# First half routed two passes earlier, the second half's statistics inside routing's block, first rows fetched ahead of the shared weights

## The chip, the cores and the metric

The kernel runs on one core of a Trainium2 chip. The metric is the time of one execution on the device in microseconds, given as the median of several runs. Five engines work side by side, each with its own queue of instructions: TensorE (PE in the profile; its weight loads are PEld), VectorE (DVE), ScalarE (ACT), GpSimd (POOL) and SyncE (SP, which here only issues DMAs). They wait for each other by semaphores.

## The reference

A transformer layer with conditioning, on 4 sequences of 1024 tokens with 128 features. `mod` holds six rows of 128 per sequence; `ga` and `gb` are pushed away from zero.

```python
sa, ca, ga, sb, cb, gb = (mod[:, i] for i in range(6))
h = layernorm(x) * (1 + ca) + sa
x = x + ga * causal_attention(h, w_q, w_k, w_v, w_o)    # 16 heads of 64
h = layernorm(x) * (1 + cb) + sb
scores = softmax(h @ router_w.T + router_bias)          # 32 experts
top 4 experts per token, their scores normalised to sum 1
y = sum over the 4 of score * down[e] @ (silu(gate[e] @ h) * (up[e] @ h))
y = y + silu(h @ sgate_w.T) * (h @ sup_w.T) @ sdown_w.T # shared expert, 512 wide
x = x + gb * y
```

Everything is float32 in and out.

## The kernel before, in words

The program is a chain of blocks; at the end of a block all engines meet. The blocks are attention, `layernorm_stats`, `routing` and `experts`.

**Attention** runs over the 4 sequences (batches) and, in each, over 8 pairs of heads. One pair of heads of one batch is a *pass*, numbered `it = b * 8 + r`, 0 to 31; pass 32 only closes the last batch. A pass has 12 units (`STEPS`): 4 key blocks for the first 512 queries (`ch` 0) and 8 for the second (`ch` 1). In unit i TensorE computes scores for unit i (`scores_t`), row maxima of the following pass (`scores`), and the product with the values for unit i-2 (`values`). Between these it projects the next pass's queries and keys (units 0, 1, 3, 4) and finishes the pass before: sums over lanes, the spread of their inverses, the output projection. All of these share one PSUM tile, `ps_p`, in an order written out by hand. ScalarE takes the exponentials, GpSimd masks the units on the diagonal (`affine_select`, line 486; units 0 to 3 and 8 to 11), VectorE takes maxima and adds the exponentials up (`add_weights`, line 1223, ten sums per pass). `values` of a diagonal unit waits for GpSimd's mask, and so does VectorE's sum. Passes of odd number also project values; the pass with r = 6 turns the next batch's rows; the pass with r = 8 closes a batch (`finish`).

Tokens are handled in two halves after attention: batches 0 and 1, and batches 2 and 3. The first half's way to its experts is threaded into the later passes of attention, at places set by constants on line 45:

```python
STATS_PASS, ROOT_PASS, LOGIT_PASSES, ROUTE_PASS = 17, 18, (20, 26), 27
SCATTER_AT = (ROUTE_PASS + 2) * STEPS + 9
```

Pass 17 takes mean and variance, pass 18 the square root (and turns the router's weights), passes 20 and 26 normalise a batch (`h2_step`), turn it and compute its router logits, and passes 27 to 31 run the 59 steps of `Part.route` (top 4, counting tokens per expert, a place for each token's row). From unit `SCATTER_AT` on GpSimd issues 64 indirect DMAs (`scatter`, line 473), which put the first half's rows into DRAM in the order of experts: three in a unit without a mask, two in the others, behind the mask. The rows themselves stand in `h2`; its second half, `h`, is also the place for the normalised rows of the next attention batch and, in `finish`, for a product.

**layernorm_stats** (lines 284 to 325) is a block of its own for the second half's mean, variance and square root. VectorE takes batch 3 whole, ScalarE squares batch 2.

**routing** fetches the expert weights (SyncE), turns them (TensorE, 8 experts between batches), copies them out of PSUM (ScalarE, `keep_weights`, two copies per expert), and does for batches 2 and 3 what the passes did for the first half: VectorE normalises (`normalise`), TensorE turns rows and computes logits, VectorE runs the 59 steps.

**experts** takes the sorted rows in blocks of 128 of one expert. SyncE loads four blocks at a time (`load`, line 1613), ahead of these, the first two parts of the shared expert's weights (`fetch_shared`, line 1607). GpSimd scatters the second half meanwhile, then gathers results; the shared expert and the sum of all follow the blocks.

Of the kernel before, what the change touches and what calls it, by code (L numbers as in the profile page):

```python
# [5 lines left out]
ALU = mybir.AluOpType  # L6
ACT = mybir.ActivationFunctionType
AX = mybir.AxisListType
# [36 lines left out]
STATS_PASS, ROOT_PASS, LOGIT_PASSES, ROUTE_PASS = 17, 18, (20, 26), 27  # L45
# [49 lines left out]
def adaln(nc, x, w_q, w_k, w_v, w_o, router_w, router_bias, gate_w, up_w, down_w, sgate_w, sup_w, sdown_w,  # L95
# [3 lines left out]
    with ExitStack() as whole:  # L99
# [21 lines left out]
        layernorm_stats(nc, sem, "ln2", xs, mean[1], rstd[1], (slice(PT, PT + TILES), slice(PT + TILES, ALL)))  # L121
# [162 lines left out]
def layernorm_stats(nc, sem, name, xs, mean, rstd, halves):  # L284


    first, second = halves
    HALF = first.stop - first.start
    both = slice(first.start, second.stop)
    with ExitStack() as ctx:  # L290
        def sb(what, shape):
            return ctx.enter_context(nc.sbuf_tensor(f"{name}_{what}", shape, F32))

        mid, var, neg_mean = sb("mid", [P, 2 * HALF, D]), sb("var", [P, ALL]), sb("neg_mean", [P, HALF])
        mean_done, squares_done, var_done, root_done, steps = [
            sem(f"{name}_{what}") for what in ("mean_done", "squares_done", "var_done", "root_done", "steps")]
        with nc.Block() as block:
            @block.vector
            def _(dve):
                step = Steps(dve, steps)  # L300
                for ts in (second, first):
                    step(nc.vector.tensor_reduce(mean[:, ts], xs[:, ts, :], AX.X, ALU.add))
                    if ts == second:
                        nc.vector.tensor_scalar(neg_mean[:], mean[:, ts], -1.0 / D, None, ALU.mult).then_inc(mean_done, 1)
                        dve.wait_ge(mean_done, 1)
                    step(nc.vector.tensor_scalar(mean[:, ts], mean[:, ts], 1.0 / D, None, ALU.mult))
                part = mid[:, 0:HALF, :]
                step(nc.vector.tensor_tensor(part, xs[:, first, :],
                                             mean[:, first].unsqueeze(2).to_broadcast([P, HALF, D]), ALU.subtract))
                step(nc.vector.tensor_tensor(part, part, part, ALU.mult))  # L310
                step(nc.vector.tensor_reduce(var[:, first], part, AX.X, ALU.add))
                dve.wait_ge(squares_done, HALF)
                nc.vector.tensor_scalar(var[:, both], var[:, both], 1.0 / D, EPS, ALU.mult, ALU.add).then_inc(var_done, 1)
                dve.wait_ge(root_done, 1)
                nc.vector.reciprocal(rstd[:, both], var[:, both])

            @block.scalar
            def _(act):
                act.wait_ge(mean_done, 1)
                for t in range(HALF):  # L320
                    at = second.start + t
                    nc.scalar.activation(mid[:, HALF + t, :], xs[:, at, :], ACT.Square, bias=neg_mean[:, t:t + 1],
                                         accum_out=var[:, at:at + 1]).then_inc(squares_done, 1)
                act.wait_ge(var_done, 1)
                nc.scalar.activation(var[:, both], var[:, both], ACT.Sqrt).then_inc(root_done, 1)
# [1655 lines left out]
```

## Time and profile before

| | us |
|---|---|
| median of 3 runs | 1625.13 (1623.23 to 1625.74) |
| the profiled execution | 1623.1 |
| its span, first to last instruction | 1621.4 |

| engine | busy us | share of the span |
|---|---|---|
| PE | 1478.0 | 91% |
| PEld | 853.8 | 53% |
| DVE | 1179.8 | 73% |
| ACT | 695.0 | 43% |
| POOL | 375.3 | 23% |

The profile's page cuts the span in 40 equal slices of 40.5 us. A digit is the busy share in tenths (9 is 90% or more), and PEclk the granted TensorE clock in tenths of full speed:

```profile
PE   5999999999999999999999999999986529999995
DVE  7867787877777787877778776888753656555788
POOL 1101000101010000001001010100585017557574
PEclk8999999999999999999999999999986669999998
```

Attention fills the slices up to about 1259 us, the statistics and routing the next two, the experts the rest. In the rows further below, a row of the timeline begins with its start and its duration in us, then engine, line of the code, operation, output<-input, the shapes and the count; in brackets stands how long the engine was idle before it and who released it. A row of waits gives engine, line, what was waited for, then the total in us, the number of waits and the longest.

### The profile page before, as it was taken

The page shows a single profiled execution, that of the slowest core. Times are in us where ns is not written, and L with a number is a line of the kernel's source. Part 1 is how long each engine was busy: PE and PEld are TensorE (multiplying, and loading weights), DVE is VectorE, ACT ScalarE, POOL GpSimd, SP SyncE. Part 2 cuts the span into 40 slices and gives each one's busy share as a digit, 9 for nine tenths or more (in the row PEclk, how much of TensorE's full clock was granted, in tenths as well). Part 3 has the DMA queues.
Part 4 walks back from the last instruction along what each step waited for, and adds up shares of the span by engine and source line. Part 5 has one row for each costly group of instructions (what it writes and reads, how often), then busy time and mean ns, then how long its engine had stood idle before and what let it go on. Part 6 is the DMA issues. An engine that isn't in the chain of part 4 may idle for free. (4 is left out here: it accounts for less than half of the span.)

```text
span 1621.4 us, 27400 instructions
## 1 busy us (share of the span) xinstructions
PE 1478.0 (91%) x9278; PEld 853.8 (53%) x9281; DVE 1179.8 (73%) x2223; ACT 695.0 (43%) x1207; POOL 375.3 (23%) x543
## 2 busy tenths in 40 slices
PE   5999999999999999999999999999986529999995
PEld 3454545455554545455554545444432419778783
DVE  7867787877777787877778776888753656555788
ACT  4654444444444444454444444444431524334221
POOL 1101000101010000001001010100585017557574
PEclk8999999999999999999999999999986669999998
DMA  9100000000000000000000000000011426667322
GB/s 355 72 1 2 2 2 2 2 2 2 2 1 2 1 2 1 2 2 2 2 2 2 2 2 2 2 2 2 28 43 37 125 86 184 176 164 191 107 54 81
DMA packets 111834, 70.79 MB, mean 44 GB/s; under 512 B 32672, under 2 KB 103904, under 8 KB 111712
## 3 DMA queue, kind: packets, MB, share of 16 engines
q1 hardware_dynamic: 103376, 51.98, 11.1%
q0 software_dynamic: 8192, 16.79, 3.7%
q8 instruction: 76, 1.25, 0.3%
q10 hardware_dynamic: 144, 0.39, 0.1%
q14 instruction: 46, 0.38, 0.1%
HBM read 32.70 MB, written 35.65 MB: 42 GB/s over the span
## 5 line engine op out<-in xcount | busy, mean ns | idle before, releaser
L1153 DVE TENSOR_REDUCE part_max<-ps_mx 128x2 f32<-128x256 f32 (+1 forms) x379 | 362.9, 958 | 190.0 <-PE ps_mx L587 119.5
L913 ACT ACTIVATE probs_t<-ps_st 128x1024 f32<-128x1024 f32 (+3 forms) x384 | 311.8, 812 | 419.4 <-PE ps_st L567 373.9
L486 POOL TENSOR_SCALAR_AFFINE_SELECT probs_t<-probs_t 128x256 f32<-128x256 f32 x256 | 113.6, 444 | 1037.3 <-ACT probs_t L913 1037.0
L612 PE MATMUL ps_o<-probs_t,v_two 128*64 128x512 f32 (+3 forms) x1536 | 335.5, 515 | 8.6 <-POOL probs_t L486 8.5
L1223 DVE TENSOR_TENSOR sums<-sums,probs_t 128x1024 f32<-128x1024 f32 (+3 forms) x256 | 218.3, 853 | 38.8 <-POOL probs_t L486 25.8
L567 PE MATMUL ps_st<-q_hi,k_hi 64*128 64x512 f32 (+2 forms) x768 | 174.8, 452 | 1.4 <-DVE part_max L1153 1.4
L567 PEld LDWEIGHTS ps_st<-q_hi,k_hi 64*128 64x128 f32 x768 | 72.0, 184 | 192.6 <-issue 158.8
L612 PEld LDWEIGHTS ps_o<-probs_t,v_two 128*64 128x64 f32 x1536 | 79.3, 136 | 153.2 <-issue 105.5
L583 PE MATMUL ps_mx<-k_hi,q_hi 64*128 64x256 f32 (+1 forms) x758 | 137.2, 358 | 16.7 <-DVE part_max L1153 13.0
L1659 POOL DMA_INDIRECT fetched<-sorted_y,slot x128 | 122.5, 957 | 71.8 <-issue 38.1
L567 PE MATMUL ps_st<-q_lo,k_hi 64*128 64x512 f32 (+2 forms) x768 | 134.4, 346 | 0.0
L567 PE MATMUL ps_st<-q_hi,k_lo 64*128 64x512 f32 (+2 forms) x768 | 134.3, 346 | 0.0
L567 PE MATMUL ps_st<-shift,ones_r 64*128 64x512 f32 (+2 forms) x768 | 134.3, 346 | 0.0
L1733 PE MATMUL ps_b<-gate_up,x_t 128*128 x384 | 101.3, 387 | 0.3 <-ACT x_t L1793 0.2
L583 PEld LDWEIGHTS ps_mx<-k_hi,q_hi 64*128 64x128 f32 x758 | 72.1, 186 | 38.8 <-DVE part_max L1153 27.3
L1927 DVE COPY hid_t<-ps_d 128x256 f32<-128x256 f32 x96 | 40.7, 424 | 66.5 <-PE ps_d L1741 64.8
L1649 POOL DMA_INDIRECT sorted_h<-h_second,slot x64 | 61.4, 960 | 77.8 <-POOLq L1424 58.6
L632 PE MATMUL ps_p<-ot,wot 128*128 128x512 f32 x128 | 73.9, 660 | 4.8 <-DVE ot L1191 3.4
L567 PEld LDWEIGHTS ps_st<-shift,ones_r 64*128 64x128 f32 x768 | 73.2, 186 | 8.6
L567 PEld LDWEIGHTS ps_st<-q_hi,k_lo 64*128 64x128 f32 x768 | 73.0, 186 | 8.4
L473 POOL DMA_INDIRECT sorted_h<-h_first,slot x64 | 70.5, 1101 | 17.2 <-issue 16.6
L1223 DVE TENSOR_TENSOR sums<-probs_t 128x768 f32<-128x768 f32 x64 | 74.3, 1161 | 0.0
(308 smaller groups left out, 2396.9 us busy)
## 6 DMA issues: line engine op xcount, KB each, us to landing
sorted_h<-h_first SPq DMA_DIRECT2D x24, 512.0 KB, 6.3
rows<-sorted_h SPq DMA_DIRECT2D x48, 256.0 KB
sorted_y<-y_rows SPq DMA_DIRECT2D x48, 256.0 KB, 2.5
xs<-in_L_attn_x_BSE SPq DMA_DIRECT2D x4, 512.0 KB, 9.7
inv_row<-inv_parts SPq DMA_DIRECT2D x128, 4.0 KB
raw<-in_L_ffn_gate_w SPq DMA_DIRECT2D x8, 256.0 KB, 3.4
raw<-in_L_ffn_up_w SPq DMA_DIRECT2D x8, 256.0 KB, 3.7
raw<-in_L_ffn_down_w SPq DMA_DIRECT2D x8, 256.0 KB, 4.2
```

The costliest lines, as they stand in the source:

```text
L473: nc.gpsimd.indirect_dma_start(sorted_h[0], bass.IndirectOffsetOnAxis(ap=slot[:, t, j:j + 1], axis=0), h2[:, t, :], None).then_inc(scatter ...
L486: nc.gpsimd.affine_select(out=d, in_=d, compare_op=ALU.is_ge, fill=0.0, base=0, pattern=[[0, 2], [1, P]], channel_multiplier=-1).then_inc( ...
L567: last = mm(ps_st[:, u % 2, hd, off:BANK], keys[rows], queries[rows], start=n == 0, stop=n == len(terms) - 1)
L583: last = mm(banks[:, hd, 0:width], queries[rows], keys[rows], start=k == 0, stop=k == len(terms) - 1)
L612: last = mm(ps_o[cols, off:BANK], v_two[:, p // 2 % 2, kb, p % 2, cols], probs_t[:, u % RING, hd, off:BANK], start=(kb == 0), stop=(kb == ...
L632: mm(ps_p[:], wot[:, p, :], ot[:, ch, :], start=True, stop=True).then_inc(op_full, 1)
L913: nc.scalar.activation(probs_t[:, u % RING, :, off:BANK], ps_st[:, u % 2, :, off:BANK], ACT.Exp).then_inc(exp_done, 1)
L1153: nc.vector.tensor_reduce(part_max[:, :, m], banks[:, :, 0:n], AX.X, ALU.max, negate=True).then_inc(max_done, 1)
L1223: nc.vector.tensor_tensor(total[:, :, off:BANK], before[:, :, off:BANK], slot[:, :, off:BANK], ALU.add).then_inc(added, 1)
L1649: nc.gpsimd.indirect_dma_start(sorted_h[1], bass.IndirectOffsetOnAxis(ap=slot[:, PT + t, j:j + 1], axis=0), h[1][:, t, :], None).then_inc( ...
L1659: nc.gpsimd.indirect_dma_start(fetched[:, t, j, :], None, sorted_y[g], bass.IndirectOffsetOnAxis(ap=slot[:, g * PT + t, j:j + 1], axis=0)) ...
L1733: last = mm(ps_b[:, k % 2, r * 2 * H:(r + 1) * 2 * H], x_t[:, k % 2, r, :], gate_up[:, expert(four, k, r), :].rearrange("p a c -> p (a c)" ...
```

## The change

Four things change.

1. Constants: the router's weights are turned in pass 2, the first half's logits are computed in passes 18 and 20, and its routing runs in passes 25 to 29. The scatters begin in unit 9 of pass 27, and every unit issues two. One wait is new: the first projection of pass 29 waits for the step that makes the block table.
2. The normalised rows of attention's last batch, and the products of `finish` for the last two batches, stand in `spare` (the tile `part.picked`) instead of `h`, since `h` now holds batch 1's rows from pass 20 on.
3. The block `layernorm_stats` goes. Its instructions stand at the head of routing's ScalarE and VectorE queues. On ScalarE the copies of the first four experts stand between the squares and the square root.
4. In `experts`, the first four loads of sorted rows are issued before the six loads of the shared expert's weights.

```diff
-STATS_PASS, ROOT_PASS, LOGIT_PASSES, ROUTE_PASS = 17, 18, (20, 26), 27
+ROUTER_PASS, STATS_PASS, ROOT_PASS, LOGIT_PASSES, ROUTE_PASS = 2, 17, 18, (18, 20), 25
...
-        layernorm_stats(nc, sem, "ln2", xs, mean[1], rstd[1], (slice(PT, PT + TILES), slice(PT + TILES, ALL)))
...
-        closed = part.picked[:].rearrange("p k t e -> p k (t e)")
+        spare = part.picked[:].rearrange("p k t e -> p (k t e)").rearrange("p (t d) -> p t d", t=TILES)
...
                         if it * STEPS + u >= SCATTER_AT:
-                            scatter(2 if kb >= CT * ch else 3)
+                            scatter(2)
...
-                            if it - 1 == ROOT_PASS:
+                            if it - 1 == ROUTER_PASS:
                                 wait(wot_copied, 3)
...
+                            if it - 4 == ROUTE_PASS:
+                                wait(part.steps, Part.PAIRED)
                             project(it + 1, (r + 1) % PAIRS, 0, ps_p[:])
...
-                            turn_h(0, ps_p)
+                            turn_h(0, ps_p, h if b + 1 < B - 1 else spare)
...
-                    each = [P, TILES, D]
+                    each, to = [P, TILES, D], h if b < B - 1 else spare
...
-                        wait(x_added, (B - 1) * CH * b)
+                        wait(x_added, 2 * CH * b)
...
-                    part = (h[:, ch * CT:(ch + 1) * CT, :] if b < B - 1 else
-                            closed[:, ch, :].rearrange("p (t d) -> p t d", t=CT))
+                    part = (h if b < 2 else spare)[:, ch * CT:(ch + 1) * CT, :]
...
+                act.wait_ge(mean_done, 1)
+                for t in range(TILES):
+                    nc.scalar.activation(mid[:, t, :], xs[:, PT + t, :], ACT.Square, bias=neg_mean[:, t:t + 1],
+                                         accum_out=var[:, t:t + 1]).then_inc(squares_done, 1)
+                keep_weights(0)
+                act.wait_ge(var_done, 1)
+                nc.scalar.activation(var[:], var[:], ACT.Sqrt).then_inc(root_done, 1)
                 for n, b in enumerate(ORDER):
                     k = n % 2
                     for i in range(2):
-                        keep_weights(2 * n + i)
+                        if 2 * n + i > 0:
+                            keep_weights(2 * n + i)
...
+                step = Steps(dve, stat_steps)
+                for b in (2, 3):
+                    ts = slice(b * TILES, (b + 1) * TILES)
+                    step(nc.vector.tensor_reduce(mean[:, ts], xs[:, ts, :], AX.X, ALU.add))
+                    if b == 2:
+                        nc.vector.tensor_scalar(neg_mean[:], mean[:, ts], -1.0 / D, None, ALU.mult).then_inc(mean_done, 1)
+                        dve.wait_ge(mean_done, 1)
+                    step(nc.vector.tensor_scalar(mean[:, ts], mean[:, ts], 1.0 / D, None, ALU.mult))
...
+                dve.wait_ge(squares_done, TILES)
+                nc.vector.tensor_scalar(var[:], var[:], 1.0 / D, EPS, ALU.mult, ALU.add).then_inc(var_done, 1)
+                dve.wait_ge(root_done, 1)
+                step(nc.vector.reciprocal(rstd[:, PT:ALL], var[:]))
 
                 normalise(0, 2)
...
-                fetch_shared(0)
-                fetch_shared(1)
-
...
                         load(g, first + k, k)
                         if g > 0:
                             store(g - 1, first + k - BUFS, k)
+                    if g == 0:
+                        fetch_shared(0)
+                        fetch_shared(1)
```

## Rows read from the trace of the kernel before

**Rows 1.** Busy time by windows: stretch, length, busy of each engine, then clock, DMA share, GB/s

```profile
408.63:442.77 34.14, 33.53 (x220) 16.83 (x218) 26.64 (x42) 15.50 (x22) 3.35 (x8) 1.00 0.01 2
1001.82:1040.96 39.14, 37.74 (x244) 19.65 (x242) 31.35 (x48) 16.67 (x24) 3.91 (x8) 1.00 0.02 2
1157.62:1197.91 40.29, 36.54 (x222) 17.78 (x220) 25.84 (x39) 15.49 (x23) 32.11 (x32) 0.92 0.13 42
1197.91:1244.80 46.89, 35.26 (x173) 14.22 (x173) 18.27 (x39) 13.73 (x19) 38.10 (x41) 0.77 0.15 46
1211.79:1224.15 12.36, 12.36 (x68) 5.29 (x70) 7.68 (x16) 5.60 (x6) 9.62 (x10) 1.00 0.17 53
1244.80:1259.10 14.30, 7.18 (x13) 2.72 (x13) 6.00 (x11) 0.00 (x0) 0.96 (x1) 0.50 0.04 10
```

**Rows 2.** Waits in pass 31, 1197.9 to 1245

```profile
PEld ps_o L612 <- POOL probs_t L486: 11.4, 5, 3.5
...
PE ps_o L612 <- POOL probs_t L486: 8.5, 4, 3.3
```

**Rows 3.** Timeline of GpSimd in pass 30

```profile
1168.50 0.43 POOL L486 TENSOR_SCALAR_AFFINE_SELECT probs_t<-probs_t 128x256 f32<-128x256 f32 x1
...
1182.22 0.96 POOL L473 DMA_INDIRECT sorted_h<-h_first,slot  x1 [0.30 <-ACT probs_t L913]
...
1188.25 0.43 POOL L486 TENSOR_SCALAR_AFFINE_SELECT probs_t<-probs_t 128x256 f32<-128x256 f32 x1
1188.84 1.99 POOL L473 DMA_INDIRECT sorted_h<-h_first,slot  x1 [0.17 <-issue]
1191.14 0.96 POOL L473 DMA_INDIRECT sorted_h<-h_first,slot  x1 [0.31 <-issue]
1192.11 0.42 POOL L486 TENSOR_SCALAR_AFFINE_SELECT probs_t<-probs_t 128x256 f32<-128x256 f32 x1
```

**Rows 4.** Timeline of the end of pass 31, and the sum over lanes at full clock

```profile
1224.04 1.08 PE L621 MATMUL ps_p<-sums,ones_c 128*64 128x512 f32 x4
...
1232.82 0.38 ACT L913 ACTIVATE probs_t<-ps_st 128x256 f32<-128x256 f32 x1 [5.53 <-PE ps_st L567]
...
1240.20 0.42 POOL L486 TENSOR_SCALAR_AFFINE_SELECT probs_t<-probs_t 128x256 f32<-128x256 f32 x1
...
1241.29 1.97 PE L621 MATMUL ps_p<-sums,ones_c 128*64 128x512 f32 x4
```

**Rows 5.** Timeline: one output projection in pass 31 and one in the closing stretch

```profile
1221.08 1.12 PE L632 MATMUL ps_p<-ot,wot 128*128 128x512 f32 x2
...
1247.34 2.07 PE L632 MATMUL ps_p<-ot,wot 128*128 128x512 f32 x2 [2.61 <-DVE ot L1191]
```

**Rows 6.** Timeline: the table load of pass 18, then statistics and the head of routing

```profile
706.65 1.28 ACT L1006 ACT_TABLE_LOAD   x1
707.95 0.22 ACT L1006 ACTIVATE var<-var 128x16 f32<-128x16 f32 x1
...
1259.43 1.22 DVE L302 TENSOR_REDUCE mean<-xs 128x8 f32<-128x1024 f32 x1 [0.32 <-PEq L418]
...
1266.78 0.25 DVE L315 RECIPROCAL rstd<-ln_var 128x16 f32<-128x16 f32 x1 [0.28 <-ACT ln_var L325]
...
1267.34 2.14 DVE L1513 TENSOR_SCALAR h_second<-xs,mean,rstd 128x128 f32<-128x128 f32 x8 [0.31 <-PEq L297]
...
1271.91 2.13 DVE L1513 TENSOR_SCALAR h_second<-xs,mean,rstd 128x128 f32<-128x128 f32 x8
...
1277.03 0.27 ACT L1494 COPY down<-ps_w 128x128 f32<-128x128 f32 x1
...
1279.12 0.90 PEld L1467 LDWEIGHTS ps_t<-ident,h_second 128*128 128x128 f32 x8
```

**Rows 7.** Timeline of SyncE's DMA issues at the head of the experts' block

```profile
1326.70 0.35 SPq L1607 DMA_DIRECT2D raw_s<-in_L_ffn_sgate_w  x1
...
1329.47 2.26 SPq L1613 DMA_DIRECT2D rows<-sorted_h  x4
```

More of the change, by code:

```diff
@@ L281, in route @@
         last.then_inc(self.steps, 1)
[L284 to L325, printed above, removed]
@@ L632, in output, with turn_h @@
                     mm(ps_p[:], wot[:, p, :], ot[:, ch, :], start=True, stop=True).then_inc(op_full, 1)
-                def turn_h(ch, dst):
+                def turn_h(ch, dst, rows=h):
                     for t in range(CT):
-                        last = tr(dst[:, t * P:(t + 1) * P], h[:, ch * CT + t, :], ident[:])
+                        last = tr(dst[:, t * P:(t + 1) * P], rows[:, ch * CT + t, :], ident[:])
                     last.then_inc(ht_full, 1)
@@ L805, in one_pass @@
                             project_v((r + 1) % PAIRS, 0)
-                        if i == 10 and it in (ROOT_PASS, *LOGIT_PASSES, ROUTE_PASS + 1, ROUTE_PASS + 3):
+                        if i == 10 and it in (ROUTER_PASS, *LOGIT_PASSES, ROUTE_PASS + 1, ROUTE_PASS + 3):
                             wait(shift_done, it * CH + 3)
-                        if i == 10 and it == ROOT_PASS:
+                        if i == 10 and it == ROUTER_PASS:
                             wait(part.rw_in, 16)
@@ L1014, in one_pass @@
                             sum_out(it, 0)
-                        if it == ROOT_PASS and i == 10:
+                        if it == ROUTER_PASS and i == 10:
                             wait(wot_full, 3)
@@ L1053, in h_step @@
                     ts = bass.ds(b * TILES, TILES)
-                    each = [P, TILES, D]
+                    each, to = [P, TILES, D], h if b < B - 1 else spare
                     a, c, op = ((xs[:, ts, :], mean[0][:, ts].unsqueeze(2).to_broadcast(each), ALU.subtract),
-                                (h[:], rstd[0][:, ts].unsqueeze(2).to_broadcast(each), ALU.mult),
-                                (h[:], row(b, CA, TILES), ALU.mult),
-                                (h[:], row(b, SA, TILES), ALU.add))[n]
+                                (to, rstd[0][:, ts].unsqueeze(2).to_broadcast(each), ALU.mult),
+                                (to, row(b, CA, TILES), ALU.mult),
+                                (to, row(b, SA, TILES), ALU.add))[n]
                     wait(h_steps, (b - 1) * 3 + n)
-                    nc.vector.tensor_tensor(h[:], a, c, op).then_inc(h_steps if n < 3 else h_ready, 1)
+                    nc.vector.tensor_tensor(to, a, c, op).then_inc(h_steps if n < 3 else h_ready, 1)
                 def means2(b):
@@ L1420, in routing @@
         logits_full, loop_steps = sem("logits_full"), sem("h2_steps")
+        mid, var, neg_mean = sb("mid2", [P, PT, D]), sb("var2", [P, PT]), sb("neg_mean2", [P, TILES])
+        mean_done, squares_done, var_done, root_done, stat_steps = [
+            sem(f"ln2_{what}") for what in ("mean_done", "squares_done", "var_done", "root_done", "steps")]
         raw_in, wt_full, wt_done = [sem("raw_in0"), sem("raw_in1")], sem("wt_full"), sem("wt_done")
```

7 lines of the change are left out of this document (6 added, 1 removed).

## Prediction

> **What bounds the kernel now.** I read the page first: TensorE is busy 91% of the span, but its row and the row of granted clock both sag in slices 30 to 33 of 40, about 1190 to 1340 us. Everything that the change touches with weight lies there, so I then cut that stretch by pass (the busy time by windows), asked what the late passes wait for, and followed GpSimd and TensorE in the timeline.
>
> I count a pass from its first exponential to the next pass's. An ordinary even pass takes 34.14 us with TensorE busy for 33.53 of them, so attention is bound by TensorE [rows 1]. A pass with router logits in it takes 39.14, that is 5.00 more. Pass 30 takes 40.29 (6.15 more) and pass 31, which has no following pass to project for and therefore less to do, takes 46.89 at a granted clock of 0.77. The closing stretch after it, 14.30 us, runs at 0.50, the lower of the two levels (1.2 GHz).
>
> Pass 31's waits say why: the weight loads and matmuls of the values stood 11.4 and 8.5 us for the causal selects on GpSimd [rows 2]. GpSimd is late because it issues the first half's scatters between selects: a select, a scatter of 1.99 us, a second of 0.96, and the next select starts 3.86 us after the one before [rows 3].
>
> **Passes 18 to 30.** Three edits have one answer. Logits for batch 0 move from pass 20 to 18, those for batch 1 from 26 to 20, routing from 27 on to 25 on, always between passes of the same parity; pass 26 gives back its 5.00 and pass 18 takes them on top of the square root that it has. Net zero. Turning the router's weights moves from pass 18 to pass 2: one transpose and one copy, nothing that a pass of 34 us shows; taken as 0. Pass 24's and 32's temporary rows go to another tile at the same size: 0. The new wait of pass 29's first projection for the block table stands behind three tiny VectorE operations of pass 28; what queues behind it on TensorE is that projection and all after it. I count it within pass 29's price.
>
> What does not cancel is the scatters. Now six fall in pass 29, most of the others in 30 and 31. After: six at the end of pass 27, 24 each in 28 and 29, ten in 30, always two per unit, where now units without a select get three. Pass 30's loss can be read to the unit. From the select at 1168.50 fourteen scatters run (two, then three in each of four units) before GpSimd reaches the next select at 1188.25, 30.63 us into the pass [rows 3]. The tenth of them ends at 1182.22 + 0.96 = 1183.18. With two per unit the select comes there, 5.07 us earlier. So pass 28 should lose 6.15 - 5.07 = 1.1 us instead of 6.15. Bounds: 0 and 6.15. Pass 29 inherits what GpSimd is behind at the end of pass 28 and also carries the last seven routing steps; bounds 0 and 6.15, and I take 3.0, near the middle. Pass 30 has ten scatters of 25: bounds 0 and 2.5, taken 0.5. Sum 4.6 against 6.15: a gain of 1.55 us, bounds a loss of 8.65 and a gain of 6.15.
>
> Here a rule of the Trainium skill speaks against the change. Row first: the scatter issued beside a VectorE sum of 128x1024 took 1.99 us, one with nothing beside it 0.96 [rows 3]. SBUF — State Buffer, section "SBUF: two separate sides", says that a DMA issued by GpSimd cannot have its descriptors written while VectorE holds the port pair that both share. By that rule every sum of such a pass could hold a scatter, where my sum takes pass 30 as it stands, with the holds that are in it; what it would give is rival (b).
>
> **Passes 31 and 32.** With no scatter left, pass 31 runs at the pace that it has where nothing holds it: from 1211.79 to 1224.15, five units, TensorE is busy for all 12.36 us at clock 1.00 [rows 1], 2.47 us per unit. Eleven units bring the last exponential to 27.2 us after the start. Now it starts at 1232.82, 34.9 after. Then come the exponential (0.38 and some 0.1 of hand-over), the select, the last values and the sum over lanes. Now the last select starts 7.4 us after that exponential, at 1240.20, and the sum over lanes, 1.97 us long, ends at 1243.26, 3.06 later; at the full clock that sum takes 1.08 [rows 4], so I take 2.6 for this piece. The end of the sum falls at 27.2 + 0.5 + 2.6 = 30.3 instead of 45.35: 15.05 us gained. If units kept an ordinary pass's pace, 34.14/12 = 2.85, it would be 11 x 0.38 = 4.1 less: 10.95.
>
> From there to 1259.11 is a chain with DMAs in it, 15.85 us, at the lower clock throughout [rows 1]. Two output projections take 2.07 us there and 1.12 at the full clock [rows 5]: 1.9 us to be had, some 1.5 more from the short matmuls around them. But TensorE stands idle for microseconds at a time in this chain, and pass 31, whose waits reach 3.5 us [rows 2], was granted only 0.77. Bounds 0 and 3.4; I take 1.35. Passes 31 and 32 together: 16.4, bounds 10.95 and 18.45.
>
> **The second half's statistics.** Now they stand by themselves from 1259.43 until routing's first operation at 1267.34: 7.91 us [rows 6]. After, they stand at the head of routing's VectorE queue, while the expert weights are fetched and turned. That would hide all of it, but ScalarE's square root is queued behind the copies of the first four experts. Counted from routing's start these end at 1277.03 + 0.27 - 1267.34 = 9.96; then a table load of 1.28 and the root of 0.22, with 0.04 between: 11.5; the reciprocal 0.25 and hand-overs: 11.85; the first batch of rows takes 1271.91 - 1267.34 = 4.57 to normalise: 16.5 with a hand-over. TensorE wants these rows at 1279.12 - 1267.34 = 11.78 [rows 6]. So what is late next is TensorE, by 4.7; the second batch, another 4.6 later, is there before its turn, since TensorE's turning of eight experts lies between. VectorE's routing chain, which ends this block, is late by the same 4.7. Gain 7.91 - 4.7 = 3.2, bounds 0 and 7.91.
>
> ScalarE: Activation LUTs, section "What ACT_TABLE_LOAD costs", puts a drain of about 1.38 us behind each load. In pass 18 the root starts at 707.95, 0.02 us after the load that began at 706.65 and took 1.28 ended [rows 6], so the rows show none; by the page the gain would be 1.8.
>
> **Rows ahead of the shared weights.** SyncE issues six loads of weights from 1326.70 and the first load of rows at 1329.47 [rows 7]. After, the rows go first: 2.77 us earlier, and TensorE waits for just these rows. The weights are wanted only after all blocks. The scatters were done before the block begins. Bounds 2 and 3.3; taken 2.8. The stages behind start that much earlier as a whole.
>
> **Sum.** 1.55 + 16.4 + 3.2 + 2.8 = 23.95. The profiled execution took 1623.1 us (span 1621.4 and 1.7 around it): 1599.15. The median of the runs shown, 1625.13, lies 2.0 above it: 1601.
>
> **Rivals.** (a) GpSimd is paced out in full passes too. Price: passes 28 and 29 each pay what pass 31 pays now, 11.4 + 8.5 = 19.9 [rows 2], pass 30 its 2.5: 42.3, against gains of 6.15 + 16.4 + 3.2 + 2.8 = 28.55: 13.75 slower, 1639. It decides where two scatters and a select cost GpSimd more than a unit costs TensorE, 2.85: a unit without a select costs it 2 x 1.26 = 2.5, one with, up to 3.86. For it: these lie on both sides. Against: pass 30 had three scatters where it fell behind, and lost only 6.15. (b) Each of a pass's ten sums (one per unit but each half's first) holds a scatter for 1.99 - 0.96 = 1.03 us [rows 3] and nothing absorbs it: passes 28 and 29 lose 10.3 each, 20.6 instead of 4.1, 16.5 later than the sum: 1617.5. For it: the 1.99 of rows 3. Against: pass 30 has such holds too and GpSimd still got through two per unit by 1183.18. (c) More comes: no backlog and the tail at the full clock: 6.15 + 18.45 + 3.2 + 3.3 = 31, 1594; with the root not late, 1589. (d) The scatters are not what holds pass 31, and only routing and the row loads gain: 6.0, 1619. Against: rows 2 names GpSimd.
>
> **Chances.** Forecast, 1595 to 1608, which takes in pass 31 at the ordinary pace (1606.6): 0.62. (b), in full or in part, 1608 to 1618: 0.18. (c): 0.10. (d): 0.03. (a) at its price: 0.05; (a) in part, ending level: 0.02. The range 1592 to 1612 leaves out (a), (d), the upper part of (b) and the lower of (c), 0.2 in all. What this kernel's runs can tell from no change is about 0.2%, 3.3 us. Faster 0.93, same 0.02, slower 0.05.
>
> **What would show it.** Pass 31 near 31 us at clock 1.00 with no wait of values on GpSimd; passes 28 and 29 one to three us above their kind; ScalarE's root behind eight copies and TensorE standing 4 to 5 us for the first rows in routing; the first row load at the head of the experts' block. Passes 28 and 29 ten us or more long, at a lowered clock, would make the prediction wrong, as would a last pass that stays above 40.

## The result and the profile after

The changed kernel takes 1601.93 us (median of 4 runs, 1597.79 to 1602.92). The kernel before, run beside it on the same chip, takes 1624.18 (1622.75 to 1625.74). The ratio is 0.9858, with a 95% interval of [0.9837, 0.9878]: 22 us or 1.4% faster. The forecast was 1601 in a range of 1592 to 1612.

The profiled execution took 1602.42 us with a span of 1600.7; before, 1623.1 and 1621.4. The 20.7 us between the two spans come apart stage by stage, and next to what the prediction gave to each stage they look less neat than the total:

| stage, in the profiled executions | before us | after us | gain | predicted |
|---|---|---|---|---|
| up to the first exponential of pass 18 | 703.23 | 703.77 | -0.54 | 0 |
| passes 18 to 30 | 494.68 | 491.46 | 3.22 | 1.55 |
| pass 31 up to the end of the sum over lanes | 45.35 | 28.67 | 16.68 | 15.05 |
| from there to the end of attention's work | 15.85 | 15.59 | 0.26 | 1.35 |
| statistics and routing, to the experts' first issue | 67.27 | 68.88 | -1.61 | 3.2 |
| from there to TensorE's first rows | 5.95 | 2.84 | 3.11 | 2.8 |
| the rest | 288.72 | 289.16 | -0.44 | 0 |

The stages sum to 20.68 (a hand-over of 0.01 left aside), against 23.95. The forecast then added 2.0, by which the profiled execution of before lay under its median. Of the execution of after it would have expected 1599.15, and that took 3.3 more; 1601 meets the median of after because that one lies 0.5 below its profiled execution, not 2.0 above.

Busy time by windows of the kernel after: pass 10 (an ordinary even one), passes 28, 29 and 30, pass 31, and the closing stretch. Columns as in [rows 1].

```profile
409.16:443.30 34.14, 33.53 (x220) 16.84 (x218) 26.64 (x42) 15.48 (x22) 3.35 (x8) 1.00 0.01 2
1086.45:1121.15 34.70, 34.05 (x220) 16.82 (x218) 25.35 (x38) 15.47 (x22) 27.86 (x28) 1.00 0.13 41
1121.15:1160.86 39.71, 37.98 (x244) 20.23 (x244) 28.96 (x56) 17.82 (x26) 33.07 (x35) 1.00 0.14 43
1160.86:1195.23 34.37, 33.56 (x220) 16.87 (x218) 27.02 (x43) 15.47 (x22) 16.22 (x21) 1.00 0.09 27
1195.23:1225.60 30.37, 27.98 (x173) 12.33 (x171) 16.03 (x26) 13.71 (x19) 3.38 (x8) 1.00 0.02 2
1225.60:1239.49 13.89, 7.17 (x13) 2.72 (x13) 6.01 (x11) 0.00 (x0) 0.00 (x0) 0.56 0.02 1
```

Beside [rows 1], GpSimd's 32 and 38 us in passes 30 and 31 have shrunk to 16 and 3, the passes are 6 and 16.5 us shorter, and their clock is back at 1.00. Passes 28 and 29 carry GpSimd's work now, and TensorE stays busy beside it. The closing stretch is nearly as it was (13.89 us for 14.30, at a clock of 0.56).

TensorE's waits in pass 31 and the closing stretch, all that there are of its matmuls (columns as in [rows 2]). GpSimd's 8.5 us are gone, and nearly all that stands here belongs to the closing chain:

```profile
PE ps_p L587 <- DVE ot L1147: 3.3, 2, 2.5
PE ps_p L599 <- DVE attn_t L1157: 1.6, 2, 0.8
PE ps_p L550 <- DVE turned_max L1128: 1.0, 1, 1.0
PE ps_p L582 <- DMA inv_row<-inv_parts: 0.8, 1, 0.8
PE ps_p L582 <- DVE part_picked L1088: 0.8, 1, 0.8
PE ps_p L576 <- DVE sums L1179: 0.2, 1, 0.2
```

Timeline of routing's head, TensorE first. The block's first operation is VectorE's at 1239.82.

```profile
1239.82 1.22 DVE L1506 TENSOR_REDUCE mean<-xs 128x8 f32<-128x1024 f32 x1 [0.33 <-PEq L373]
...
1252.07 0.99 PE L1408 MATMUL ps_w<-ident,raw 128*128 128x128 f32 x6 [0.99 <-ACT down L1453]
1256.63 1.97 PE L1426 MATMUL ps_t<-ident,h_second 128*128 128x128 f32 x8 [3.57 <-DVE h_second L1487]
1259.79 3.59 PE L1434 MATMUL ps_r<-part_rwt,ht 128*128 128x32 f32 x16 [1.19 <-ACT ht L1470]
...
1268.85 1.04 PE L1426 MATMUL ps_t<-ident,h_second 128*128 128x128 f32 x8
```

And VectorE and ScalarE in the same stretch:

```profile
1246.72 0.17 DVE L1517 TENSOR_SCALAR var<-var 128x16 f32<-128x16 f32 x1
...
1250.08 1.28 ACT L1462 ACT_TABLE_LOAD   x1
1251.37 0.22 ACT L1462 ACTIVATE var<-var 128x16 f32<-128x16 f32 x1
...
1251.62 0.25 DVE L1519 RECIPROCAL rstd<-var 128x16 f32<-128x16 f32 x1 [4.73 <-ACT var L1462]
```

The root is late as foretold: the variance is there at 1246.89, and VectorE stands 4.73 us until ScalarE has copied four experts and loaded its table. TensorE turns the first rows 16.81 us after the block began (forecast 16.5), after a wait of 3.57. What was not foretold is the row after it: the same eight transposes take 1.97 us where the next batch's take 1.04, the logits 3.59 us, and from the first batch to the second pass 12.2 us where it was 8.41 before (1279.23 to 1287.64).

Busy time by windows shows the clock there, first after, then before:

```profile
1251.10:1254.50 3.40, 0.99 (x6) 0.62 (x6) 2.81 (x10) 2.33 (x10) 0.00 (x0) 1.00 0.75 221
1254.50:1268.20 13.70, 10.30 (x44) 8.56 (x45) 8.10 (x14) 4.95 (x14) 0.00 (x0) 0.50 0.24 69
```

```profile
1278.00:1291.60 13.60, 10.35 (x80) 8.46 (x79) 2.52 (x3) 9.67 (x28) 0.00 (x0) 1.00 0.75 213
```

After, TensorE works 0.99 of 3.40 us at the full clock, then stands for the rows, and the 13.7 us that follow are granted the lower level; before, the same work ran at 1.00.

The head of the experts' block, SyncE and TensorE, to be read beside [rows 7]:

```profile
1308.70 2.03 SPq L1595 DMA_DIRECT2D rows<-sorted_h  x4
1310.77 0.64 SPq L1592 DMA_DIRECT2D raw_s<-in_L_ffn_sgate_w  x1
...
1311.54 1.12 PE L1700 MATMUL ps_a<-ident,rows 128*128 128x128 f32 x4 [6.12 <-DMA rows<-sorted_h]
```

### The profile page after: what moved, and what is told of

The parts are those of the page before. It is cut to its first block and busy times, and to the rows that moved or that the text cites. A ratio compares the mean times of both kernels' runs of the same rounds, so it can differ in the third digit from the quotient of the medians.

```text
span 1600.7 us, 27390 instructions
## 1 busy us (share of the span) xinstructions
PE 1475.2 (92%) x9278; PEld 856.4 (54%) x9281; DVE 1180.4 (74%) x2223; ACT 694.2 (43%) x1207; POOL 376.6 (24%) x543
## 5 line engine op out<-in xcount | busy, mean ns | idle before, releaser
L567 PE MATMUL ps_o<-probs_t,v_two 128*64 128x512 f32 (+3 forms) x1536 | 331.2, 510 | 0.1
```

Source lines behind the costliest of these rows:

```text
L567: last = mm(ps_o[cols, off:BANK], v_two[:, p // 2 % 2, kb, p % 2, cols], probs_t[:, u % RING, hd, off:BANK], start=(kb == 0), stop=(kb == ...
```

## The experiments

The theory after the result: the 22 us are the scatters' move and little else; the statistics' move brings nothing, because TensorE's wait for the late root costs the 3.6 us that it stands and about as much again in clock. Rivals: something other than the scatters held pass 31; the statistics' stretch is set by the weights' arrival.

**The parts alone.** The passes' part of the change, with the block `layernorm_stats` and the shared weights first, as before (the diff is against the change):

```diff
+        layernorm_stats(nc, sem, "ln2", xs, mean[1], rstd[1], (slice(PT, PT + TILES), slice(PT + TILES, ALL)))
...
+                fetch_shared(0)
+                fetch_shared(1)
...
-                    if g == 0:
-                        fetch_shared(0)
-                        fetch_shared(1)
```

> Only the first part of the change: the first half's router, logits, routing and scatters earlier, with the rows of the last batch in the other tile; the statistics keep their own block and the shared weights go first. Theory (nearly all of the gain is in passes 30 and 31): attention ends 19.6 us earlier than before, all behind it as before: about 1604.7 us. By the sum of the prediction 18.0 us: 1606. Rival (a third of the 22 us comes from the statistics and the row loads): 1609 or more.

Measured: 1603.27 us (1602.54 to 1604.58) against 1624.12, ratio 0.9873 [0.9858, 0.9888]. Attention's work ends at 1237.64, 21.5 us earlier than before. Nearly all of the gain is this part. What follows is not all as it was: from the block's first operation, at 1237.96, to the experts' first issue pass 68.97 us, where before has 67.27, though nothing there was edited. The first two batches lie 10.4 apart (1258.60 and 1268.99) instead of 8.41, and the clock is at the lower level for all of the first stretch below, at 1.00 for the second, and down again for 6.9 us behind it:

```profile
1237.96:1258.50 20.54, 6.05 (x25) 4.42 (x26) 16.15 (x30) 8.34 (x32) 1.22 (x6) 0.50 0.33 96
1258.50:1261.90 3.40, 2.21 (x20) 2.00 (x18) 0.26 (x1) 2.77 (x6) 0.00 (x0) 1.00 0.86 250
```

So the 68.88 of the change are no loss by the statistics' move: with the statistics in their own block this stage takes as long. It shows none of the forecast gain either.

The statistics alone, on the kernel before:

```diff
-        layernorm_stats(nc, sem, "ln2", xs, mean[1], rstd[1], (slice(PT, PT + TILES), slice(PT + TILES, ALL)))
...
+                keep_weights(0)
+                act.wait_ge(var_done, 1)
+                nc.scalar.activation(var[:], var[:], ACT.Sqrt).then_inc(root_done, 1)
```

> The kernel before with one edit, the second half's statistics at the head of routing's queues with the root behind the first four experts' copies, as the change has it. The prediction's term: 3.2 us faster, 1621. Theory since then (the wait of TensorE for the late first rows also brings its clock down, and the first to the second batch takes 12 us instead of 8.4): the experts begin 68 to 69 us after the first operation that follows attention, where before it is 67.3: 1624 to 1626, no gain or a small loss. Rival (the two-step fall of the clock in the changed kernel came from how attention ends there): 64 us, 1621.

Measured: 1624.01 us against 1624.44, ratio 0.9997 [0.9985, 1.0009]. TensorE's rows:

```profile
1276.91 1.97 PE L1425 MATMUL ps_t<-ident,h_second 128*128 128x128 f32 x8 [3.01 <-DVE h_second L1486]
...
1288.66 1.04 PE L1425 MATMUL ps_t<-ident,h_second 128*128 128x128 f32 x8
```

The block began at 1260.49. The first rows are turned at 16.42, 3.4 us earlier than before, where they came 19.80 us after the statistics began; the second at 28.17, where it was 28.21. All 3.4 us went between the two batches, 11.75 us apart. The experts' first issue comes at 67.31, before 67.27. The term of 3.2 measures nothing. The clock did not fall behind the wait here, it had not yet risen; before, it rose 18.6 us after the statistics began, here 25.8:

```profile
1260.49:1286.30 25.81, 14.64 (x61) 11.67 (x61) 17.69 (x32) 12.26 (x43) 0.89 (x6) 0.50 0.42 124
```

The row loads alone, on the kernel before:

```diff
-                fetch_shared(0)
-                fetch_shared(1)
...
+                    if g == 0:
+                        fetch_shared(0)
+                        fetch_shared(1)
```

> The kernel before with one edit, the first four loads of sorted rows issued ahead of the six loads of the shared expert's weights. Theory: TensorE's first rows come 2.8 to 3.1 us after the block's first issue earlier than now, all of it at the end: about 1621. Rival (the weights that are now issued later are late in their turn, or the blocks run behind on another transfer): 1624, no change.

Measured: 1619.49 us against 1624.72, ratio 0.9970 [0.9959, 0.9981]. In the trace TensorE's first rows come 2.96 us after the block's first issue instead of 5.95: 3.0 us, the lower part of what the ratio allows (3 to 7). The three parts' medians, 20.9, 0.4 and 5.2 us, add up to more than the change's 22, but within the intervals of their ratios.

**The root's place.** The change, with the root ahead of the first four experts' copies:

```diff
+                act.wait_ge(var_done, 1)
+                nc.scalar.activation(var[:], var[:], ACT.Sqrt).then_inc(root_done, 1)
                 keep_weights(0)
-                act.wait_ge(var_done, 1)
-                nc.scalar.activation(var[:], var[:], ACT.Sqrt).then_inc(root_done, 1)
```

> The changed kernel with ScalarE's square root ahead of the copies of the first four experts instead of behind them. Theory (the late root makes TensorE wait 3.6 us for the first rows, and this wait costs the granted clock behind it): the root comes about 7.2 us after routing's start, the first rows about 12.1, TensorE turns them within 0.5 us of when it is free; from the first batch's turning to the second's 8.4 us instead of 12.1; the experts' block begins about 59.6 us after VectorE's first operation instead of 68.9; the time is about 1593 us, 9 less than the changed kernel's. Rival (the queue alone: a wait of 5 us moves, the clock has no part, and the copies now wait for the root): the wait goes, the stretch from first to second batch stays 12, about 1597 us.

Measured: 1593.68 us (1591.71 to 1595.8), ratio 0.9817 [0.9803, 0.983], 8 us less than the whole change. TensorE's rows show 7.4 of them. Between the two profiled executions another 1.7 lie in pass 17, which took 40.21 us in the change and 38.52 here, though nothing differs there:

```profile
1244.73 6.04 PE L1408 MATMUL ps_w<-ident,raw 128*128 128x128 f32 x24 [4.30 <-DMA raw<-in_L_ffn_down_w]
1250.80 1.10 PE L1426 MATMUL ps_t<-ident,h_second 128*128 128x128 f32 x8
...
1261.43 1.04 PE L1426 MATMUL ps_t<-ident,h_second 128*128 128x128 f32 x8
```

TensorE's matmuls no longer wait for the rows. They are turned 12.36 us after the block began (1238.44), the second batch at 22.99, and the experts begin at 61.47 instead of 68.88: 7.4 us. The batches still lie 10.6 apart, not 8.4, since 6.8 us from 1253.9 run at the lower clock, behind a wait of 1.19 us for ScalarE's copy.

**The clock apart from the wait.** The change as it is, the root late, but TensorE turns the identity 28 times while it would stand. This computes nothing that is used.

```diff
+                    if n == 0:
+                        pe.wait_ge(rwt_done, 1)
+                        for _ in range(FILL):
+                            nc.tensor.transpose(ps_m[:, 0:P], ident[:], ident[:])
```

> The changed kernel with 28 more transposes of the identity on TensorE just before it waits for the first rows; the root stays late. Theory (the clock falls because TensorE stands idle): the first rows are turned at 16.8 us as in the changed kernel, but the stretch to the second batch is 8.4 to 9 us instead of 12.1 at a granted clock near 1.00, the block 3 to 4.7 us shorter, about 1598 us. Rival (that stretch is long because ScalarE and the weight loads are out of step behind the late root): it stays 12 us, 1602 us or, where the filler overruns the wait, up to 3 us more.

Measured: 1597.66 us (1595.53 to 1599.69), ratio 0.9839 [0.9825, 0.9852], 4 us less than the change.

```profile
1251.83 3.22 PE L1422 MATMUL ps_m<-ident 128*128 128x128 f32 x28
1255.56 1.09 PE L1431 MATMUL ps_t<-ident,h_second 128*128 128x128 f32 x8 [0.51 <-DVE h_second L1492]
1257.85 1.94 PE L1439 MATMUL ps_r<-part_rwt,ht 128*128 128x32 f32 x16 [1.19 <-ACT ht L1475]
```

The first rows come no earlier (16.43 us after the block's 1239.13), but their turning takes 1.09 us instead of 1.97, the logits 1.94 instead of 3.59, and the second batch follows after 9.26 us. The experts begin at 64.35, 4.5 us earlier than in the change, 2.9 earlier than before (67.27), near the 3.2 of the forecast, and 4.6 earlier than with the statistics unmoved behind the same attention (68.97). The weights for the turns between the two batches are fetched within 0.4 us of when they were, so they are not what spread the batches to 12.2. Of the 7.4 us between the change and the kernel with the root first, the clock takes 4.5 by this run; the other 2.9 are the wait, which the run before removed with it. The clock around the first rows, where the change has 0.50:

```profile
1249.70:1259.90 10.20, 7.41 (x63) 6.62 (x62) 9.17 (x21) 4.59 (x12) 0.00 (x0) 1.00 0.53 155
```

**Keeping the clock up where it falls.** On top of the root first, transposes of the identity in routing's head, where TensorE waits for the first weights and behind each turn of the second half's rows:

```diff
+                pe.wait_ge(rwt_done, 1)
+                busy(16)
                 for n, b in enumerate(ORDER):
...
                     last.then_inc(ht_full, 1)
                     if n < 2:
+                        busy(6)
```

> The root ahead of the expert copies, as in e1_root_first (1593.7), and now TensorE is also given transposes of the identity wherever it stands in the second half's rows: 16 before the first expert weights, 6 behind each turn of a batch. They compute nothing that is used. Theory (what is left of the lost term is TensorE's clock, which falls after a stretch in which the engine stood): the granted clock is 1.0 from about 4 us earlier on and no longer falls before the second batch; first to second batch 8.4 us instead of 10.6, the experts begin some 59 us after the block's first operation instead of 61.5: 1591 to 1592. Rival (the 10.6 are set by the weights' arrival or by the copies on ScalarE): first to second stays at 10.6 or more, the time at 1593 to 1595 with the added transposes on top.

Measured: 1593.48 us (1589.23 to 1595.53), ratio 0.9799 [0.9784, 0.9814]. In the trace the batches lie 8.47 apart and the experts begin at 59.7 instead of 61.47, as the theory says: 1.8 us. The median shows 0.2 us of it, the ratio 3; the two runs were made on different chips, and their intervals overlap. What the stretch gained is seen in the trace, not in the time, and the runs below leave open how much of it is the transposes' work.

Also on top of the root first, but in the waits of attention's closing chain (six places, of which two are shown):

```diff
                             spread_inverse(it - 1, 0)
+                            if final:
+                                busy(16)
...
                             output(it - 1, (r - 1) % PAIRS, 0)
+                            if final:
+                                busy(5)
```

> The root ahead of the expert copies, as in e1_root_first (1593.7), and now TensorE is given transposes of the identity in the waits of attention's closing chain (5 to 16 each, into a bank that nobody reads). Theory of the prediction's term 'from there to the end' (bounds 0 and 3.4; 0.26 came): the chain of 15.6 us would go at the full clock if TensorE did not stand in it: output projections 1.12 instead of 2.07, chain 12.5 to 13.5, whole kernel 1591 to 1592. Rival (the chain is its copies, row transfers and VectorE's products): chain 15 to 16 whatever the clock, kernel 1593 to 1595.

Measured: 1591.68 us (1588.71 to 1594.25), ratio 0.9798 [0.9782, 0.9813]; this interval overlaps that of the root alone. From the end of the sum over lanes the closing chain takes 12.53 us instead of 15.59. In the timeline:

```profile
1223.35 1.91 PE L686 MATMUL ps_mx<-ident 128*128 128x128 f32 x16
1226.04 1.12 PE L587 MATMUL ps_p<-ot,wot 128*128 128x512 f32 x2 [0.78 <-DVE ot L1164]
```

The output projection is back at 1.12 us, against 2.07 in [rows 5]. So 3.06 of this chain are clock, near the prediction's upper bound of 3.4, and the change got 0.26 of it in its profiled execution. The two other kernels here with transposes in this chain have 12.53 and 12.52; in the kernels with the change's attention and none, the chain takes between 14.64 (the filler's) and 15.59.

In this kernel, without transposes in routing, the two batches of rows lie 8.41 apart, at clock 1.00, though the root alone had 10.6. So the 8.47 above do not show by themselves what routing's transposes do.

Both edits in one kernel:

> e7_busy_routing and e8_busy_close together: the root first, transposes of the identity in the waits of the closing chain and of routing's head. Theory (both keep TensorE's clock up and neither delays what waits): closing chain 12.5, the experts 59 to 60 us after the block's first operation instead of 61.5: 1589 to 1591. Rival (the gains are those of where the clock happened to fall, and one takes the other's place): 1591.7 or more, as e8_busy_close.

Measured: 1590.36 us (1588.65 to 1591.04), ratio 0.9786 [0.9773, 0.98]: the fastest of all with the next, 34 us under the kernel before. By the intervals it is not told apart from the closing chain's part alone. The closing chain takes 12.53, the batches lie 8.47 apart, the experts begin at 60.86 (59.7 in the kernel with routing's part alone).

And on top of both, transposes in the last third of routing:

```diff
+                busy_w(30)
                 part.count(nc, pe, ps_m)
                 part.rank(nc, pe, ps_m[:])
+                busy_w(45)
                 pe.wait_ge(part.steps, Part.PLACED + 1)
                 part.number_blocks(nc, pe, ps_m, ident)
+                busy_w(20)
```

> e10_busy_both, and transposes of the identity also in TensorE's waits for VectorE's routing chain at the end of the block: 30 ahead of the count, 45 ahead of the block numbers, 20 behind. Theory (in e1_root_first the experts' first 6 us run at the lower clock since TensorE stood before them): they start at the full clock, 1 to 2 us less than e10_busy_both. Rival (the transposes end late and hold the block numbers, or the first blocks wait for transfers and not for TensorE): the same or 1 to 4 us more.

Measured: 1590.3 us (1589.52 to 1592.99), ratio 0.9796 [0.9782, 0.9809]: no difference from the run above. The timeline says that the run did not test its theory:

```profile
1300.26 1.11 PE L1733 MATMUL ps_a<-ident,rows 128*128 128x128 f32 x4 [3.75 <-DMA rows<-sorted_h]
```

The last transposes end at 1296.50, 3.75 us before the first rows are there, and the experts' first 6.7 us are again granted the lower clock. Whether they would start at the full clock without that stand stays open. The batches lie 9.20 apart here, with the transposes that gave 8.47 twice, and 3.4 us between them (1255.2 to 1258.6) are granted the lower clock. From the block's first operation to the experts the three kernels with transposes in routing take 59.70, 60.86 and 60.14, the two with the root first and none there 61.47 and 62.44: a gain of one to two us is likely, but it is not shown.

**The scatters.** The kernel before, without them. The first half's rows are then not written, and the experts work on what stands there; only attention's passes are compared:

```diff
-                        if it * STEPS + u >= SCATTER_AT:
-                            scatter(2 if kb >= CT * ch else 3)
...
-                scatter(PT * TOPK)
...
+                    if g > 0:
+                        sp.wait_ge(scattered[g], 16 * PT * TOPK)
-                    sp.wait_ge(scattered[g], 16 * PT * TOPK)
```

> The kernel before without the first half's 64 scatters (its rows are then not written, and the experts work on what stands there; all other instructions are the same). Theory (GpSimd's scatters are what lengthens pass 30 and holds pass 31): pass 30 at 34 to 35, pass 31 with its close at 44 to 45, as after the change: 23 us less, about 1601. Rival (d) of the prediction: something else holds pass 31; it stays above 55, 1615 or more.

Measured: 1600.12 us in one run, span 1598.4. Passes 30 and 31 (with the closing stretch) by windows:

```profile
1158.45:1192.90 34.45, 33.84 (x222) 16.95 (x220) 26.65 (x44) 15.48 (x23) 3.34 (x8) 1.00 0.01 2
1192.90:1237.36 44.46, 35.31 (x186) 15.06 (x184) 23.69 (x46) 13.71 (x19) 3.38 (x8) 0.85 0.02 2
```

34.45 and 44.46 us, where before has 40.29 and 61.20 and the change 34.37 and 44.26. Rival (d) is out: the scatters held both passes, all of it. Pass 29, which carries six of them before, is as long without (40.62 against 40.61).

The change with three scatters in units without a select, as before, but from the new place on:

```diff
-                            scatter(2)
+                            scatter(2 if kb >= CT * ch else 3)
```

> The changed kernel with three scatters in a unit without a mask, as before the change, instead of two. Theory (GpSimd's backlog into the masks of units 8 to 11 is what pass 30 lost 6.15 us to before): pass 28 takes about 40.3 us instead of 34.7, pass 29 about as much more as GpSimd is behind, 1 to 4 us, pass 30 as before or shorter, since the scatters end sooner; pass 31 stays at 44 us with the close: 6 to 9 us more, about 1609 us. Rival (only an empty pass 31 counts, the rate in full passes does not): pass 28 stays 34.7, 1602 us.

Measured: 1611.02 us (1610.47 to 1616.36), ratio 0.9919 [0.9904, 0.9934], 9 us more than the change. In the profiled execution, which at 1616.36 is 5 us longer than the other three, pass 28 takes 40.67 instead of 34.70 and pass 29 45.26 instead of 39.71: 11.5 us for one scatter more in a few units. In each of the two passes 6.8 us are granted the lower clock (from 1121.6 and from 1162.5). In pass 28 the wait named for TensorE's matmuls is no longer GpSimd itself:

```profile
PE ps_mx L538 <- DVE part_max L1109: 3.1, 1, 3.1
```

VectorE's maxima came late behind its sums, which wait for the selects: the timeline has the select at 1119.78, the sum at 1120.29, the maxima at 1121.43 and TensorE's matmul at 1122.17. So it is the count per unit, not only the place, that decides.

## Why the prediction came out as it did

*The scatters in full passes.* Forecast: 28 loses 1.1, 29 3.0, 30 0.5, where pass 30 lost 6.15. Pass 30 without scatters, which carries the numbering of blocks as pass 28 does after, takes 34.45; against it pass 28 loses 0.3 after, and pass 30 before lost 5.84. Pass 29 loses 2.1 against an odd pass's 37.63 (0.4 of it TensorE's new wait for the block table), pass 30 0.2. That is 2.6 instead of 5.84, a gain of 3.3, and the table has 3.22. The step was right, but the losses it counted were too large, so that it forecast half of the gain. GpSimd's own rows by line, passes 28 and then 29 (line, operation, count, busy time, mean ns, idle before it):

```profile
L428 POOL DMA_INDIRECT sorted_h<-h_first,slot x21 | 25.3, 1206 | 5.6 <-issue 5.3 <-ACT probs_t L870 0.3
L441 POOL TENSOR_SCALAR_AFFINE_SELECT probs_t<-probs_t 128x256 f32<-128x256 f32 x7 | 2.9, 414 | 1.8 <-ACT probs_t L870 1.7
```

```profile
L428 POOL DMA_INDIRECT sorted_h<-h_first,slot x26 | 30.8, 1183 | 6.7 <-issue 6.7
L441 POOL TENSOR_SCALAR_AFFINE_SELECT probs_t<-probs_t 128x256 f32<-128x256 f32 x9 | 3.8, 419 | 0.1
```

In pass 28 GpSimd waits for exponentials for 1.7 us before its selects: a little slack. In pass 29 that is 0.1: GpSimd is full for the whole pass. So pass 29 stands at the edge of rival (a), that GpSimd paces a full pass, at a cost of 2.1 us at most and not 20. How much of the 2.1 is GpSimd's is not shown, as the last routing steps stand in this pass too: before, pass 29 lost 3.0 to routing steps (40.61 against 37.63), and taking its six scatters away gave nothing. With one scatter more per unit the rival comes, at 6 us a pass in the profiled execution. Its price in the prediction was too high from the start: 11.4 and 8.5 us [rows 2] are waits of weight loads and of matmuls for the same selects, side by side, and pass 31 as a whole lost 16.5.

Rival (b) rested on the scatter of 1.99 us beside a sum, this one of the kernel before:

```profile
1188.76 1.23 DVE L1223 TENSOR_TENSOR sums<-sums,probs_t 128x1024 f32<-128x1024 f32 x1 [5.82 <-ACT probs_t L913]
```

The sum ends at 1189.99 and the scatter at 1190.83, 0.84 later. The two scatters behind the next two selects, 1.73 and 1.46 us long, end 0.85 us after their sums (of 0.96 and 0.69 us). In the change's trace 23 of the 24 scatters longer than 1.0 us end 0.83 to 0.85 us after a sum that was running when they began, while seven scatters beside which a sum began only later took 0.95 to 0.98. So not every sum holds a scatter, and a hold is about as long as what is left of the sum; the rival counted a full hold for each. Holds are there: 21 scatters at a mean of 1.206 us are 21 x 0.246 = 5.2 us over 0.96, and 26 at 1.183 are 5.8. The Trainium skill, SBUF — State Buffer, section "SBUF: two separate sides", lets the descriptors of a GpSimd DMA wait while VectorE holds the port pair that both share; the trace agrees in that some scatters take up to 1.99 us beside a sum. All holds together are half of the rival's 10.3 per pass, and pass 28 with its holds is only 0.3 us longer than a pass of its kind without scatters.

*Pass 31.* The forecast put the last exponential at 27.2 us and the end of the sum at 30.3; they came at 25.97 and 28.67. Eleven units took 2.36 us each, not 2.47. In the stretch from which the pace was read GpSimd was still busy for 9.62 of 12.36 us [rows 1], but that is not what made the difference: the same five units take 12.37 after as well (exponentials at 1204.62 and 1216.99), with no scatter in them. The other six units are shorter, the first four 9.39 us and the last two 4.21, so five units from the middle were no measure of all eleven. The last piece was sized too large too: from the last select to the end of the sum the prediction's rows give 3.06 - 1.97 + 1.08 = 2.17, where it took 2.6, and the trace has 2.15. Gain 16.68 against 15.05.

*The closing chain.* Taken at 1.35 of 3.4, it gave 0.26 in the profiled execution and up to 1.2 in those of other kernels with the same attention (14.64). The bound was right, as the run with transposes in it shows (3.06). The clock fell here as before, though nothing had slowed pass 31: it is at 0.50 from 1227.2 on, while TensorE stands 2.5 us for the first output projection, and with the chain's waits filled it did not fall.

*The statistics.* This is the step that failed. Its first half held: the root behind four experts' copies, first rows at 16.81 (forecast 16.5). TensorE stood for 3.57 us, not 4.7, since its weights too were turned only by 1253.06, 13.2 us after the block began and not 11.78. The second batch was indeed there before its turn (normalised by 1261.15, turned at 1268.85). The sentence that failed is that routing's chain "is late by the same 4.7". The lateness grew behind the wait, because TensorE's work up to the second batch then ran at the lower clock, 12.2 us instead of 8.4. With the clock kept up by the filler the stage came 2.9 us under before's, near the term. Gain 0.0 alone, against 3.2. The stage's loss of 1.6 in the whole change is not this step's: with the statistics unmoved behind the same attention it lost 1.7, so between these two executions the move gave 0.1. The prediction had counted the stages behind attention as only shifted in time; that the clock would stand otherwise in them was no term of it. The prediction had read the clock's fall behind GpSimd's waits in pass 31 and did not ask for it here, behind a wait that the change itself makes.

The Trainium skill, ScalarE: Activation LUTs, section "What ACT_TABLE_LOAD costs", counts a drain of about 1.38 us with each switch of tables, beside the load. Here the load begins 0.02 us after the last copy's end (1249.79 + 0.27 to 1250.08) and the root 0.01 us after the load's (1250.08 + 1.28 to 1251.37), so this trace shows no drain at either place.

*The row loads.* 3.11 us against 2.8, and 3.0 alone.

Passes' gains that were 1.6 to 1.7 us too small twice over, and a median that lay otherwise to its profiled execution, covered a statistics stage that came out 4.8 worse than forecast and a closing chain 1.1 worse. That the total met the forecast within 1 us is luck; the mechanism of the main terms, the scatters in pass 31 and the rows ahead of the weights, was right.

## What to carry to other kernels

Work for an engine that also feeds the main chain belongs where the chain has slack, at a rate that this engine can carry within the unit: the same 64 scatters cost 23 us at the end of attention, at most 2.6 us two passes earlier, and 9 more in the median with one too many per unit. A wait moved onto TensorE has to be priced twice, once for the time it stands and once for the clock of the work behind it; and before an edit hides something behind another engine's queue, look at what stands in that queue (the root ahead of the copies instead of behind them was worth 7.4 us of the traces). Where the waits can't be removed, idle transposes in them kept the clock and gave 2 to 3 us in a chain of 14.6 to 15.6.

## What the runs showed of the hardware

A stand of TensorE of 3.6 us in routing went with 13.7 us at the lower clock; filled with transposes, the same work had 10.2 us at the full clock and then 3.4 at the lower. In the closing chain the clock stayed at 1.00 for all of it once its waits were filled:

```profile
1223.90:1234.74 10.84, 7.61 (x46) 5.05 (x44) 5.92 (x11) 0.00 (x0) 0.00 (x0) 1.00 0.02 1
```

Inside attention the clock falls behind shorter stands too, in some executions and not in others. In pass 18 TensorE waits 0.77 us for ScalarE's copy of the queries, behind the load of the root's table, and 0.61 for VectorE. In one execution of the kernel with transposes in routing, the stretch with these waits and the next:

```profile
708.50:711.90 3.40, 2.03 (x19) 1.18 (x18) 2.15 (x8) 3.37 (x5) 0.41 (x1) 1.00 0.00 0
711.90:715.30 3.40, 3.40 (x10) 1.33 (x12) 1.97 (x4) 1.52 (x3) 0.41 (x1) 0.50 0.02 5
```

In the change's profiled execution the same waits stand in the first of these two, and the clock stayed up:

```profile
707.10:710.50 3.40, 2.08 (x18) 1.06 (x16) 2.15 (x7) 3.35 (x6) 0.41 (x1) 1.00 0.00 0
710.50:713.90 3.40, 3.35 (x22) 1.47 (x22) 2.10 (x5) 2.13 (x5) 0.41 (x1) 1.00 0.02 5
```

Pass 18 took 41.80 us with the fall and 40.33 in the change, 1.5 more. Pass 1 has 40.77 us in the first execution against 39.20 in the kernel with only the root moved, again with 3.4 us at the lower clock. Two such passes are 3 us, half of the 6.3 by which the runs of this kernel lie apart; differences of a few us between two kernels are better read from the stage in the trace than from two medians.
